# Moving the normalisation of the gathered message rows from VectorE to ScalarE in a graph network's update stage

**Trace summary.** One profiled execution on the slowest core, in us unless ns is written; L12 is line 12 of the kernel. 1 busy time (PEld: TensorE's weight loads), 2 busy tenths in 40 slices (PEclk: granted clock), 3 DMA queues, 4 the chain that ended last, 5 costly groups with the idle time before them and its releaser, 6 DMA issues.

```text
span 3335.2 us, 62762 instructions
## 1 busy us (share of the span) xinstructions
PE 2906.6 (87%) x16863; PEld 2152.1 (65%) x16863; DVE 2814.1 (84%) x7962; ACT 2554.9 (77%) x5795; POOL 2298.5 (69%) x1958
## 2 busy tenths in 40 slices
PE   7967787888878999999999999999999999999920
PEld 2326676767766677777777777777776767666710
DVE  8879999999996888888877888888889999999920
ACT  1548898898898888888888888888887887777710
POOL 2665676667205888888758888888568888777576
PEclk9989999999999999999999999999999999999965
DMA  2034565455434333333334333333355445445432
GB/s 88 2 77 152 164 191 176 152 172 158 141 124 135 105 112 110 116 107 119 99 112 129 107 106 114 108 118 107 105 156 150 147 146 155 144 144 150 127 104 78
DMA packets 270700, 417.52 MB, mean 125 GB/s; under 512 B 87484, under 2 KB 92493, under 8 KB 269606
## 3 DMA queue, kind: packets, MB, share of 16 engines
q1 hardware_dynamic: 231974, 349.26, 33.2%
q0 software_dynamic: 38400, 64.48, 7.5%
HBM read 244.16 MB, written 170.76 MB: 124 GB/s over the span
## 4 chain that ended last, share of the span: by engine, by line
PE 39%; DVE 30%; issue 15%; ACT 6%; DMA 4%; POOL 3%; SPq 2%; DVEq 1%; POOLq 0%; ACTq 0%
PE ps L1077 12%; DVE x_bn L335 6%; PE ps L1096 5%; PE ps L1095 5%; PE ps L1050 4%; DVE n_bn L335 4%; DVE n_norm L1833 4%; DVE x_sum L1559 3%; PE ps L1094 3%; DVE x_out L1575 2%; PE ps L1033 2%; POOL sorted_tab L672 2%; DVE x_sum L1569 2%; PE ps L1064 2%; SPq L604 2%
## 5 line engine op out<-in xcount | busy, mean ns | idle before, releaser
L762 POOL TENSOR_TENSOR n_scaled<-n_norm,g_rows 128x512 f32<-128x512 f32 x369 | 481.2, 1304 | 402.0 <-DVE n_norm L1833 398.4
L1077 PE MATMUL ps<-n_T,w 128*128 128x512 f32 x1476 | 704.0, 599 | 13.0 <-ACT n_relu L1319 12.6
L767 POOL TENSOR_TENSOR n_out<-n_scaled,c_rows 128x512 f32<-128x512 f32 x369 | 542.0, 1469 | 102.3 <-POOL n_scaled L762 102.3
L1296 ACT ACTIVATE n_norm<-n_in,n_sh,n_rs 128x128 f32<-128x128 f32 x1476 | 603.9, 482 | 0.0
L1095 PE MATMUL ps<-w,n_relu 128*128 128x128 f32 x2952 | 570.7, 275 | 0.0
L1096 PE MATMUL ps<-w,n_relu 128*128 128x128 f32 x2952 | 570.7, 275 | 0.0
L1319 ACT ACTIVATE n_relu<-ps,folded 128x512 f32<-128x512 f32 x738 | 462.3, 678 | 88.1 <-PE ps L1077 87.4
L1833 DVE TENSOR_SCALAR n_norm<-ps,n_bn,n_rs 128x128 f32<-128x128 f32 x1476 | 504.3, 404 | 13.5
L1095 PEld LDWEIGHTS ps<-w,n_relu 128*128 128x128 f32 x2952 | 445.8, 191 | 106.0 <-issue 106.0
L1077 PEld LDWEIGHTS ps<-n_T,w 128*128 128x128 f32 x1476 | 263.2, 191 | 325.9 <-issue 325.3
L1096 PEld LDWEIGHTS ps<-w,n_relu 128*128 128x128 f32 x2952 | 448.2, 192 | 0.0
(11 more groups left out here) (217 smaller groups left out, 6298.5 us busy)
## 6 DMA issues: line engine op xcount, KB each, us to landing
n_in<-h_tab SPq DMA_DIRECT2D x294, 256.0 KB, 2.7
h_tab<-n_out SPq DMA_DIRECT2D x246, 256.0 KB, 3.2
x_tab<-x_out SPq DMA_DIRECT2D x123, 256.0 KB, 4.1
h_tab<-h_out SPq DMA_DIRECT2D x123, 256.0 KB, 3.3
n_add<-x_tab SPq DMA_DIRECT2D x123, 256.0 KB, 3.1
x_in<-in_x SPq DMA_DIRECT2D x97, 256.0 KB, 4.0
out<-n_out SPq DMA_DIRECT2D x97, 256.0 KB, 2.6
e_rinv<-inv_tab SPq DMA_DIRECT2D x600, 32.0 KB
```

Source lines behind the costliest of these rows:

```text
L762: pool.tensor_tensor(out=n_scaled[q][:, :, :], in0=n_norm2[q][:, :, :], in1=wide(g2_rows[:, l, :]), op=ALU.mult).then_inc(f["scaled"], 1)
L767: ins = pool.tensor_tensor(out=n_out[q][:, :, :], in0=n_scaled[q][:, :, :], in1=wide(c_rows[:, l, :]), op=ALU.add)
L1077: mm = pe.matmul(bank(1 + k), w1[:, l, k * P:(k + 1) * P], n_T[r % 4][:, :], start=True, stop=True)
L1296: ins = act.activation(n_norm[r % 4][:, j, :], n_in[r % 8][:, j, :], ACT.Identity, bias=n_sh[q][:, j:j + 1], scale=n_rs[q][:, j:j + 1])
```

**Timings so far.**

| what | value |
|---|---|
| median time | 3341.28 us |
| profiled execution, its own time and its span | 3336.97 us, 3335.2 us |
| granted TensorE clock, mean of the span | 0.965 of full speed |
| busy over the span: PE, DVE, ACT, POOL | 87%, 84%, 77%, 69% |
| busy in 500 to 600 us: DVE, ACT, PE, POOL | 96.83, 88.62, 80.97, 66.69 us of 100 |
| busy in 900 to 1000 us: DVE, ACT, PE, POOL | 95.44, 96.39, 76.44, 0.00 us of 100 |
| normalised message rows are made from, to | 285.2 us, 895.3 us |

**Computes.**

```python
h = jnp.maximum(_layernorm(x), 0.0)
# L0, the update stage:
msg_in = jnp.concatenate([h[src], edge_attr], axis=-1)
msg = jax.nn.relu(msg_in @ W_msg + b_msg)
mean_msg = segment_sum(msg, dst) / max(counts, 1)
y = jnp.concatenate([h, mean_msg], axis=-1) @ W_upd + b_upd
x = x + jax.nn.relu(_layernorm(y) * gamma + beta + h)
# L1: x = x + attention_network(relu(_layernorm(x)), src, dst, ...)
```

**Patch.** VectorE no longer writes the normalised rows (four operations on 128x128 for each chunk). It writes a bias, minus mean times reciprocal deviation, for the 128x4 rows of a chunk, and ScalarE applies reciprocal deviation and bias in four activations with a ReLU, as the last part of its list in a step. The ReLU that follows the transposition stays. A semaphore `shift` stands between the two engines, and VectorE's reuse of its small buffers waits for `shift` and `normed` in the new places.

```diff
@@ -162,7 +162,7 @@
         def named(k, names):
             return {n: sem(f"{k}_{n}") for n in names}
 
-        m = named("m", ["stats", "std", "rstd", "normed", "turned", "turned_copy", "proj", "value", "inv_in", "sums",
+        m = named("m", ["stats", "std", "rstd", "shift", "normed", "turned", "turned_copy", "proj", "value", "inv_in", "sums",
                         "mean"])
         line_in = sem("line_in")
         line_step = sem("line_step")
@@ -265,6 +265,7 @@
             m_bn = ring("m_bn", 2, [P, R, 3], update_ctx)
             m_sd = ring("m_sd", 2, [P, R], update_ctx)
             m_rs = ring("m_rs", 2, [P, R], update_ctx)
+            m_sh = ring("m_sh", 2, [P, R], update_ctx)
             m_norm = ring("m_norm", 2, wide_shape, update_ctx)
             m_aT = ring("m_aT", 2, line, update_ctx)
             m_bT = ring("m_bT", 2, line, update_ctx)
@@ -1172,6 +1173,18 @@
                     act.activation(x_T[r % 3][:, :], bank(0), ACT.Identity, bias=vec_cols[:, L * NV + 1:L * NV + 2]
                                    ).then_inc(u["turned_copy"], 1)
 
+            def normalise_message(v):
+                c = m_begun.get(v)
+                if c is not None:
+                    q = c % 2
+                    act.wait_ge(m["shift"], c + 1)
+                    if c >= 2:
+                        act.wait_ge(m["turned"], c - 1)
+                    for j in range(R):
+                        ins = act.activation(m_norm[q][:, j, :], m_src[c % 3][:, j, :], ACT.Relu,
+                                             bias=m_sh[q][:, j:j + 1], scale=m_rs[q][:, j:j + 1])
+                    ins.then_inc(m["normed"], 1)
+
             def keep_message(v):
                 c = m_begun.get(v)
                 if c is not None:
@@ -1233,6 +1246,7 @@
                 normalise_x1(v - 8)
                 message_value(v - 4)
                 keep_x1(v - 9)
+                normalise_message(v - 2)
 
             act.wait_ge(folded_ready, 1)
 
@@ -1584,7 +1598,7 @@
                 if c is not None:
                     dve.wait_ge(gathered[c % 4], 128 * (c // 4 + 1))
                     if c >= 2:
-                        dve.wait_ge(m["normed"], c - 1)
+                        dve.wait_ge(m["shift"], c - 1)
                     pair_stats(dve, m_bn[c % 2], m_src[c % 3]).then_inc(m["stats"], 1)
 
             def line_tables(v):
@@ -1625,7 +1639,7 @@
                     step(dve.scalar_tensor_tensor(ln_v[:, 1, :], ln_v[:, 0, :], 1.0, num_i[:, :], ALU.add, ALU.add))
                     step(dve.reciprocal(ln_share[:, :], ln_v[:, 1, :]))
 
-            def normalise_message(v):
+            def message_scales(v):
                 c = m_begun.get(v)
                 if c is not None:
                     q = c % 2
@@ -1633,11 +1647,9 @@
                     dve.reciprocal(m_rs[q][:, :], m_sd[q][:, :]).then_inc(m["rstd"], 1)
                     dve.wait_ge(m["rstd"], c + 1)
                     if c >= 2:
-                        dve.wait_ge(m["turned"], c - 1)
-                    for j in range(R):
-                        ins = dve.tensor_scalar(m_norm[q][:, j, :], m_src[c % 3][:, j, :], m_bn[q][:, j, 1:2],
-                                                m_rs[q][:, j:j + 1], ALU.subtract, ALU.mult)
-                    ins.then_inc(m["normed"], 1)
+                        dve.wait_ge(m["normed"], c - 1)
+                    dve.scalar_tensor_tensor(m_sh[q][:, :], m_bn[q][:, :, 1], -1.0, m_rs[q][:, :], ALU.mult, ALU.mult
+                                             ).then_inc(m["shift"], 1)
 
             def fold_rows(v):
                 if m_begun.get(v) != FOLD_AT:
@@ -1686,7 +1698,7 @@
                 scales_of(v - 1, "", x_bn, x_sd, x_rs, x_sh, "normed")
                 message_statistics(v)
                 line_tables(v)
-                normalise_message(v - 2)
+                message_scales(v - 2)
                 sum_messages(v - 5)
                 fold_rows(v - 5)
                 average(v - 8)
```

**Outcome.** Run time stayed within half a per cent, up by 0.19%.

The changed kernel takes 3346.64 us (median of 13 runs, 3343.25 to 3354.07), beside 3341.06 us for the kernel before (13 runs, 3337.41 to 3345.05). The ratio is 1.0019 with an interval of 1.0011 to 1.0027: 5.6 us slower, where 15 us faster were forecast.

The account below looks back on a forecast made before the run. VectorE was taken to bound the message part; its 23 us saving was cut to 16 us by ScalarE's remaining idle time, and some more by mutual waiting, so 15 us came off: 3326 us, range 3317 to 3340 us.

Parts of the forecast that it names:

- What bounds the message part: Message part of the update stage: VectorE sets the pace, 24.83 us for four steps, in which one chunk is prepared.
- What VectorE saves: Step with the message normalisation: 0.9 to 0.95 us of VectorE's time goes per chunk, 23 us over 25 chunks.
- What ScalarE pays: ScalarE takes over four activations a chunk, priced at 1.65 us for each chunk.
- That ScalarE's idle time holds the new work, leaving 0.65 us by which the period can shrink: ScalarE, before its square roots: 2.3 us idle a period holds the activations; the 0.65 us left caps the gain at 16 us.
- The message rows reach TensorE later, and TensorE has idle time for it: Message rows come at the end of ScalarE's step; TensorE's idle time was to absorb this, with no cost given.
- The way to the other side that was named: ScalarE's idle time takes up only about 1.2 us; periods grow 0.45 us, to 3352 us; slower by over 0.2%: chance 0.07.

Follow-up runs that it names:

- the second pair of profiles: The kernel before and the changed kernel each profiled once more, with no edit; the executions took 3338.79 and 3346.78 us.

**Why the prediction was wrong.**

**What bounds the message part.** Right: VectorE sets the pace before, with a typical period of 24.8 us for four steps and one chunk. (The mean is 25.31 us, mainly as four of the 24 periods have 2.82 us of other work on VectorE.)

**What VectorE saves.** Right: 0.9 to 0.95 us in each of 25 periods, 23 us. With VectorE relieved and ScalarE given nothing (the kernel then leaves the normalisation out), it took 3318.4 us, 22.3 us less than before.

**What ScalarE pays.** Right as a price: 1.65 us a chunk forecast, 1.64 us measured.

**That ScalarE's idle time holds the new work, leaving 0.65 us by which the period can shrink.** This is the step that failed. The idle time, 2.3 us a period, was summed over four steps and set against 1.65 us of work that falls into one. The lists of the two engines are tied within each step: as the code has it, VectorE's reciprocal waits for ScalarE's square roots of the same step, and those wait for VectorE's statistics of the same step, so that neither engine can run ahead by more than a part of one. VectorE's long steps are the one with the message statistics and the one with the message sum (6.54 us each in the period read); the third took 6.50 us and the fourth 5.25 us. The change shortens the third step to 5.54 us and puts 1.54 us of ScalarE's time into exactly this step, ahead of the step in which ScalarE was already the longer engine (6.12 us against 5.25 us). ScalarE therefore still waits in one step (19.6 us of idle time left in 600 us) and VectorE, relieved, waits in another (22.6 us, where it was 1.3 us). That is 0.9 us more waiting a period against the 0.94 us saved: nearly the whole gain is gone. It was not a full ScalarE that took it, but the place of its work.

**The main cause, in microseconds.** The same work on ScalarE, made one step earlier, where VectorE is the longer engine, gave 3323.7 us: that is 5.3 us above the kernel without the work, and 17.0 us below the kernel before. In the change's own place, but with TensorE no longer waiting for the rows, it gave 3340.7 us. So of the 22.3 us saved, the work itself takes back 5.3 us and its place in the step order another 17.0 us. (The last difference also holds the change in what TensorE transposes, and TensorE's wait for the nodes' rows, 37.8 us in 600 us against 22.5 us; but VectorE waits for TensorE in neither, and ScalarE 9.8 and 6.5 us.) The end of the update stage, one profile each, says the same without the stage behind it: 981.8 us with VectorE's saving alone, 984.2 us with the work a step earlier, 1000.6 us with the work in the change's place and no wait for the message rows, 1002.6 and 1003.8 us in the kernel before, 1005.1 and 1008.2 us in the changed one. One step earlier the kernel came within 3 us of the 3326 us forecast: setting ScalarE's idle time of the whole period against the work was good enough where the work lay in the right step.

**The message rows reach TensorE later, and TensorE has idle time for it.** Half wrong, and the smaller error. TensorE waited 52.9 us for them in 600 us, where it had waited 6.8 us, and taking that wait away (the kernel then leaves the normalisation out of the result) gave 6.0 us back: the difference between a change that brings nothing (3340.7 us) and one that costs 5.6 us (3346.6 us). How these 6.0 us come about is shown only in part: ScalarE waits 2.3 us in 600 us for the transposed message rows, which it does in none of the other kernels, and VectorE waits for TensorE in none at all.

**The way to the other side that was named.** It was the mechanism that came: ScalarE's idle time and its new work lie in different places, and only part of the one takes up the other. It gave 0.45 us a period and 3352 us; the mean period grew by 0.08 us (25.31 to 25.39 us; by 0.25 us in the second pair of profiles) and the time is 3346.6 us. A time slower by over 0.2%, as this way gives it, had a chance of 0.07, and one within 0.2%, where the measured 0.19% lies, 0.16. That it was ranked so low is because the steps were not lined up. VectorE's four steps (6.54, 6.54, 6.50, 5.25 us) and ScalarE's were all in the trace of before. ScalarE works for 5.17 us in a step without messages, and for 6.12 us in the fourth, with the copies of the transposed rows (0.95 us); the new work adds 1.54 us. Adding up the longer engine of each step gives 25.7 us for the kernel before (ScalarE is the longer one in the fourth step), 25.9 us for the changed one (6.54, 6.54, 6.71, 6.12 us), 24.8 us with the work a step earlier (6.54, 6.90, 5.25, 6.12 us), and 24.7 us with VectorE's saving alone. The measured mean periods, 25.31, 25.39, 24.57 and 24.43 us, stand in the same order and differ by nearly as much: 0.1 us up, 0.7 and 0.9 us down, where the sums give 0.2 us up, 0.9 and 1.0 us down. The sums themselves are too long, since a part of a step can be run ahead. How much is an estimate from these numbers: in the kernel before ScalarE is 0.87 us the longer one in one step and VectorE hardly waits; in the changed kernel it is 1.17 us and then 0.87 us the longer one, 2.04 us in a row, and VectorE waits 0.95 us a period, so about 1.1 us were taken up. With the same activations added to ScalarE and VectorE's work kept it is 1.08 us in a row, and VectorE waits 0.17 us a period, which fits.

**What the Trainium skill says.** In Perfetto Trace Analysis, section Optimizing Scalar/DVE Operations, it says that offloading some work from a saturated DVE to ScalarE may make sense. The trace agrees that VectorE was saturated (580.21 us busy of 600) and ScalarE was not (536.04 us), and the move pays 17.0 us in one step and costs 5.6 us in the next, with the same busy shares to start from.

**What stays open.** That the gain of 15 us didn't come is shown in the update stage, but most of the 5.6 us by which the kernel is slower may lie outside it. Of the 7.9 to 9.3 us between the spans of the profiled executions of the two kernels, 2.5 to 4.4 us arise in the update stage, and 3.7 to 6.8 us in the attention stage, which the change does not touch. That stage took 2161.8 and 2162.3 us in two profiles of the kernel before, 2166.0 and 2168.6 us in two of the changed one, and 2164.6 to 2169.6 us in four other edited kernels, one of which was 22.3 us faster as a whole. All six profiles of edited kernels lie above both of the kernel before. Whether this is more than chance, and what makes it, was not tried; the whole-kernel differences given above hold it too.

**What to carry to other kernels.**

Where engines work through fixed lists with waits inside a step, idle time is good only in the step in which it lies: lay the steps of both engines side by side, take the longer one of each step, and forecast from the difference between that sum before and after the change, not from busy shares over the period. The sum alone is too long (25.7 us for a mean period of 25.31 us here), because a lead of about 1 us could be run up. Work that is moved to another engine should land in a step in which the giving engine is still the longer one, and early enough that its reader is not held. A change of this kind is worth trying one step earlier and one step later before it is dropped: here that was 23 us between two places.

**What the runs showed of the hardware.**

TensorE's granted clock moved a little without deciding the time. In 300 to 900 us it was 0.97 of full speed (2.4 GHz) before, 0.95 in the changed kernel and 0.93 in its repetition; in 510 to 520 us of the changed kernel it was 0.53, close to the lower level of 1.2 GHz, with TensorE busy for 7.49 of the 10 us. With TensorE not waiting for the message rows it was 0.97. It did not simply follow that wait: with the work a step earlier no message row was waited for, the clock was 0.95 all the same, and that kernel was the fastest of those that compute everything.
